# The first token tile's last-stage products, moved in between the four last shared-expert tiles of a transformer-like kernel

## The chip, the cores and the metric

The kernel runs on one core of one Trainium2 chip. The metric is the time of one execution in device microseconds (us); the figure for a kernel is the median over its runs. Chances in this document speak of faster or slower by over 1%, and of no change within 1%.

The core has a matrix engine (PE, also TensorE; its weight loads are listed as PEld), a vector engine (DVE), a scalar engine (ACT), a general engine (POOL) and a queue engine (SP). Each works through its own list of instructions in order, and they wait for one another by counting semaphores. TensorE writes its products into the eight banks of an accumulation memory, `ps[:, 0..7, :]`.

## The reference

The input `x` has 32 batch elements of 32 tokens and 256 channels: 1024 tokens. Two blocks follow each other, each with a residual sum:

```python
x = x + _L0_ffn_ref(_L0_cond_ref(x, itok_B_1_198, W0), ...)     # first block
x = x + _L1_ffn_ref(_L1_cond_ref(x, itok_B_0_7, W1), ...)       # second block
```

- `_L0_cond_ref` and `_L1_cond_ref` mix the 32 tokens of each batch element with a 32x32 matrix that is picked for it (`einsum('bct,bcd->bdt')`). They are called the first and the second mixing here.
- `_L0_ffn_ref` is attention (16 query heads, 4 key heads), then a mixture of experts: each token goes to its best 4 of 32 experts, each expert is silu(x Wg) * (x Wu) Wd of inner width 128, and one shared expert of the same form takes all tokens.
- `_L1_ffn_ref`, the last stage, on z = the mixed tokens:

```python
h = relu(z @ W1 + b1);  alpha = softmax(h @ W2 + b2)            # 256 -> 256 -> 8 weights
vx = einsum('krd,bsd->bskr', V, z)                              # 256 -> 8 x 64
out = einsum('bsk,bskd->bsd', alpha, einsum('kdr,bskr->bskd', U, vx))
```

## The kernel before, in words

**Tiles.** The 1024 tokens are 8 token tiles of 128 (four batch elements each). `h_sb[:, i, :]` holds token tile i of the running sum through the whole kernel. All products are in 32-bit floats; TensorE executes each of them as two matmul records, so that two products of 128x256 are listed as "x4".

**The expert loop.** After attention there are 71 expert tiles, numbered m = 0 to 70: m = 0 to 3 are the shared expert on token tiles 0 to 3, m = 4 to 35 one tile for each expert, m = 36 to 66 overflow tiles for experts with more than 128 tokens, and m = 67 to 70 the shared expert on token tiles 4 to 7. The last four are called the last four shared tiles. A turn m of the loop is, on TensorE: transpose the rows of m + 1 (L1437), gate and up product of m (L1461 or L1467), for an overflow tile the transpose of m - 1 (L1479), down product of m - 2 (L1502). ACT copies the transposes (L673), takes a tanh of the gate (L681) and copies the down product of m - 2 out (L695); DVE makes silu(gate) * up (L951, L958). SP stores each expert tile's result into the DRAM table `expert_out` (L482). The down products of the shared tiles are not stored: DVE adds them straight to `h_sb` (`shared_add`, L1080). In turn m = 69 it adds that of m = 67 and in turn 70 that of m = 68; those of 69 and 70 are added behind the loop.

**Gathering the experts' results.** For every token tile POOL issues four gathers (`pick_up`, L559) from `expert_out`, one for each of the four experts of a token, and DVE adds them with their weights to `h_sb` (`combine`, L1069, four instructions). Token tile 0 draws on the 32 full expert tiles alone, so its gathers and its combine run inside the loop (turns 62 to 65 on DVE). The gathers of token tiles 1 to 7 wait until every expert tile is stored; those of a tile may overwrite the buffers of the tile two before it once that is combined.

**The last stage.** Per token tile i TensorE does, in this order of need: the mixing (`mix_tokens`, L1625, into bank 0, copied by ACT at L765), the hidden product (`hidden_product`, L1635, bank 1, relu by ACT at L772), the low-rank product (`vx_product`, L1653, bank 2 or 3), the weights' product (`alpha_product`, L1644, bank 4), four transposes (`transpose_vx`, L1607, bank 5) and the output product (`low_rank_out`, L1615, bank 6 or 7). DVE and ACT turn the weights' product into the softmax (`softmax_alpha`, L1184 to L1189, and ACT's exponential, L777), DVE scales the low-rank product by it (`scale_vx`, L1195), ACT copies the transposes (L784), and DVE adds the output product to `h_sb` (`finish`, L1201), from where SP stores it.

**The order around the change.** It is written out by hand. On TensorE, behind the last down products: mixing of tile 0; a wait for all shared sums; hidden, low-rank and weights' product of tile 0; eight matmuls on zeros (`keep_warm(WARM_COMBINE)`, L1227, bank 7); mixing of tile 1. Then for i = 1 to 6: hidden(i), low-rank(i), transposes(i - 1), weights(i), mixing(i + 1), output product(i - 1). So the output product of a tile stands between the mixing of a later tile and that tile's hidden product. On DVE, behind the loop: the last two shared sums, then for each i combine(i + 1), softmax(i), scaling(i), finish(i - 1).

Of the kernel before, what the change touches and what calls it, by code (L numbers as in the profile page):

```python
# [7 lines left out]
B, S, H = 32, 32, 256  # L8
TOK = B * S
P = 128  # L10
NT = TOK // P
# [23 lines left out]
WARM_START, WARM_COMBINE = 36, 8  # L35
# [36 lines left out]
def build(nc, x, cond0, cond1, w_cond0, w_cond1, consts, ln1, ln2, wq, wk, wv, wo, gate, bias_e,  # L72
# [6 lines left out]
    with ctx:  # L79
# [291 lines left out]

        logits_at = slice(H, H + E)
# [219 lines left out]
        def _(act):  # L592
# [103 lines left out]

            squares_first(0, 0)
# [62 lines left out]

            def copy_z(i):
                act.wait_ge(z_filled, i + 1)
                if i >= 2:
                    act.wait_ge(vx_filled, i - 1)
                nc.scalar.activation(zT[:, i % 2], ps[:, 0, 0:H].rearrange("p (c t) -> p c t", c=HC), ACT.Copy).then_inc(z_copied, 1)  # L765

            def hidden_relu(i):
                act.wait_ge(hid_filled, i + 1)
                if i >= 2:
                    act.wait_ge(alpha_filled, i - 1)  # L770
                for hc in range(HC):
                    last = nc.scalar.activation(hT[:, i % 2, hc], ps[:, 1, hc * P:(hc + 1) * P], ACT.Relu, bias=b1_sb[:, hc:hc + 1])  # L772
                last.then_inc(hid_ready, 1)

            def alpha_of(i):
                act.wait_ge(alpha_shifted, i + 1)
                nc.scalar.activation(al[:, i % 2, 1], al[:, i % 2, 0], ACT.Exp, accum_out=al[:, i % 2, 3, 1:2]).then_inc(alpha_exp, 1)  # L777

            def copy_vxT(i):
                act.wait_ge(vxT_filled, i + 1)  # L780
                if i >= 2:
                    act.wait_ge(o_filled, i - 1)
                for half in range(2):
                    nc.scalar.activation(vxT[:, i % 2, 2 * half:2 * half + 2],  # L784
                                         ps[:, 5, half * 2 * P:(half + 1) * 2 * P].rearrange("p (m t) -> p m t", t=P),
                                         ACT.Copy).then_inc(vxT_ready, 1)

            act.wait_ge(ld_l1, 16 * LATER_L1)
            copy_z(0)
            hidden_relu(0)  # L790
            for i in range(NT):
                if i:
                    hidden_relu(i)
# [932 lines left out]
```

## Time and profile before

| what | value |
|---|---|
| median of 3 runs | 368.24 us (368.01 to 370.12) |
| the profiled execution's own time | 371.33 us |
| its span in the trace | 369.2 us |
| TensorE busy | 351.4 us, 95% of the span |
| DVE, ACT, POOL busy | 232.2, 141.7, 175.0 us |
| granted TensorE clock, mean | 0.995 of full speed |

The span is what the trace covers; the execution's own time has 2.1 us around it. The profiled execution is 3.1 us above the median of the runs. In the rows further down, times are from the start of the span. A row of a timeline merges neighbouring instructions of one line; its length runs to the modelled end of the last of them, so the next row can begin before it. The start of the next row is the better measure of what the engine's time was taken for.

### The profile page before, as it was taken

The numbers are of one execution on the slowest core, as the hardware profiler recorded it, in microseconds if no ns is written. First come the engines' busy times: TensorE is split into PE (matmuls) and PEld (weight loads), VectorE is DVE, ScalarE is ACT, GpSimd is POOL, SyncE is SP. The second block draws the span as 40 slices with busy tenths as digits, with TensorE's granted clock in tenths as the row PEclk, the third lists the DMA queues.
The fourth block names the chain that finished last, engine by engine and source line by source line (L and its number), as shares of the span: only waits on it lengthen the run. The fifth ranks groups of instructions, "written<-read, shape, count | busy, mean of one in ns | idle before, by whom it ended". The sixth has DMA issues, their size and how long they took to land.

```text
span 369.2 us, 7381 instructions
## 1 busy us (share of the span) xinstructions
PE 351.4 (95%) x2483; PEld 256.6 (70%) x2484; DVE 232.2 (63%) x677; ACT 141.7 (38%) x446; POOL 175.0 (47%) x161
## 2 busy tenths in 40 slices
PE   8999999999999999999986998699999999899996
PEld 3554454544545888888865997699788888578774
DVE  2476568976784865556773667546676455576652
ACT  0610200123043234331153775377677676133331
POOL 1037255957574033333336775235777710677700
PEclk9999999999999999999999999899999999999999
DMA  3965000000006999260003699865777782234410
GB/s 116 295 208 227 1 2 0 2 2 0 2 2 182 287 287 358 74 241 17 28 14 72 149 178 149 168 146 158 206 219 228 188 174 88 74 118 123 128 44 28
DMA packets 28243, 46.03 MB, mean 125 GB/s; under 512 B 6864, under 2 KB 22736, under 8 KB 27312
## 3 DMA queue, kind: packets, MB, share of 16 engines
q1 hardware_dynamic: 22912, 32.65, 27.4%
q0 software_dynamic: 4656, 12.72, 17.2%
q8 instruction: 21, 0.34, 0.4%
q10 hardware_dynamic: 640, 0.20, 0.3%
q14 instruction: 14, 0.11, 0.1%
HBM read 34.93 MB, written 10.62 MB: 123 GB/s over the span
## 4 chain that ended last, share of the span: by engine, by line
PE 83%; DMA 8%; DVE 5%; issue 2%; ACT 1%; POOL 1%; SPq 0%; ACTq 0%; DVEq 0%
PE ps L1274 16%; PE ps L1371 16%; PE ps L1461 8%; PE ps L1502 7%; PE ps L1467 7%; DMA expert_out<-arena 5%; PE ps L1615 4%; PE ps L1307 4%; PE ps L1653 4%; PE ps L1437 4%; PE ps L1353 2%; PE ps L1331 2%; PE ps L1635 2%; PE ps L1625 1%; DMA arena<-normed_tokens,src_i 1%
## 5 line engine op out<-in xcount | busy, mean ns | idle before, releaser
L572 POOL DMA_INDIRECT arena<-normed_tokens,src_i x63 | 61.3, 973 | 40.4 <-PE ps L1437 18.0
L1274 PE MATMUL ps<-xT,arena 128*128 128x512 f32 x160 | 71.2, 597 | 0.2
L536 POOL TENSOR_TENSOR arena<-arena 128x1024 f32<-128x1024 f32 x20 | 47.1, 2357 | 43.6 <-DVEq L859 43.6
L1371 PE MATMUL ps<-arena 128*128 128x256 f32 x256 | 61.9, 387 | 0.0
L1274 PEld LDWEIGHTS ps<-xT,arena 128*128 128x128 f32 x160 | 29.6, 190 | 35.3 <-issue 34.4
L1371 PEld LDWEIGHTS ps<-arena 128*128 128x128 f32 x256 | 46.2, 190 | 5.7 <-issue 0.2
L951 DVE SCALAR_TENSOR_TENSOR arena<-arena,ps 128x128 f32<-128x128 f32 x71 | 20.4, 287 | 46.3 <-ACT arena L681 46.2
L552 POOL TENSOR_SCALAR ring<-iota,rank_k,cst 128x128 f16<-128x128 f16 x28 | 21.8, 793 | 53.8 <-DVE rank_k L937 53.8
L673 ACT ACTIVATE arena<-ps,ln_sb 128x128 f32<-128x128 f32 x142 | 44.1, 367 | 7.0 <-PE ps L1437 6.6
L559 POOL DMA_INDIRECT arena<-expert_out,slot_i x32 | 30.8, 962 | 27.3 <-DMA expert_out<-arena 17.9
L1467 PE MATMUL ps<-arena 128*128 128x128 f32 x256 | 35.1, 281 | 5.2 <-ACT arena L673 5.2
L1502 PE MATMUL ps<-arena 128*128 128x256 f32 (+1 forms) x126 | 38.2, 385 | 0.0
L1467 PEld LDWEIGHTS ps<-arena 128*128 128x128 f32 x256 | 32.0, 196 | 6.0 <-ACT arena L673 5.9
L1461 PE MATMUL ps<-arena 128*128 x124 | 32.4, 384 | 0.2 <-issue 0.2
L695 ACT ACTIVATE arena<-ps 128x256 f32<-128x256 f32 x63 | 24.3, 385 | 19.5 <-PE ps L1502 13.1
L650 ACT ACTIVATE arena<-ps 128x512 f32<-128x512 f32 x32 | 16.5, 602 | 33.3 <-PE ps L1353 33.3
L681 ACT ACTIVATE arena<-ps 128x128 f32<-128x128 f32 x71 | 19.7, 278 | 21.2 <-PE ps L1467 14.3
L1437 PE MATMUL ps<-cst,arena 128*128 128x128 f32 x126 | 24.6, 277 | 2.0 <-DMA arena<-normed_tokens,src_i 2.0
L1437 PEld LDWEIGHTS ps<-cst,arena 128*128 128x128 f32 x126 | 17.3, 142 | 8.2 <-DMA arena<-normed_tokens,src_i 2.6
L1461 PEld LDWEIGHTS ps<-arena 128*128 128x128 f32 x124 | 21.1, 190 | 2.6 <-issue 0.7
L1502 PEld LDWEIGHTS ps<-arena 128*128 128x128 f32 x126 | 19.4, 194 | 2.4 <-issue 0.2
L853 DVE TENSOR_TENSOR arena<-ps,arena 128x1024 f32<-128x1024 f32 x10 | 12.2, 1219 | 10.8 <-PE ps L1274 10.6
(182 smaller groups left out, 525.9 us busy)
## 6 DMA issues: line engine op xcount, KB each, us to landing
expert_out<-arena SPq DMA_DIRECT2D x63, 128.0 KB, 2.9
arena<-wed SPq DMA_DIRECT2D x2, 2048.0 KB, 10.5
arena<-wq SPq DMA_DIRECT2D x2, 1024.0 KB, 10.0
arena<-wo SPq DMA_DIRECT2D x1, 2048.0 KB, 8.0
arena<-weg SPq DMA_DIRECT2D x1, 2048.0 KB, 11.2
arena<-weu SPq DMA_DIRECT2D x1, 2048.0 KB, 17.4
arena<-weg SPq DMA_DIRECT2D x1, 1536.0 KB, 10.7
arena<-weu SPq DMA_DIRECT2D x1, 1536.0 KB, 14.3
```

Source lines behind the costliest of these rows:

```text
L536: nc.gpsimd.tensor_tensor(dst, a, b, ALU.add).then_inc(rope_done, 1)
L552: last = nc.gpsimd.tensor_scalar(ring[:, i % 2, k, :], iota16[:], rank_k[:, i, k:k + 1], cst[:, C_TOK + i:C_TOK + i + 1], ALU.is_equal, AL ...
L559: pool.indirect_dma_start(out=yg[:, i % 2, k, :], out_offset=None, in_=rows, in_offset=bass.IndirectOffsetOnAxis(ap=slot_i[:, i, k:k + 1], ...
L572: pool.indirect_dma_start(out=xg[:, n % XG, :], out_offset=None, in_=xd, in_offset=bass.IndirectOffsetOnAxis(ap=src_i[:, n // E, n % E:n % ...
L673: last = nc.scalar.activation(xgT[:, m % 2, hc, :], ps[:, B_X[m % 2], hc * P:(hc + 1) * P], ACT.Copy, scale=ln2_sb[:, hc:hc + 1])
L695: nc.scalar.activation(ye[:, n % XB, :], ps[:, B_Y[m % 2], 0:H], ACT.Copy).then_inc(y_copied, 1)
L1274: last = nc.tensor.matmul(slot(job)[:, e, :], w, xT[:, hc, c * CW:(c + 1) * CW], start=(hc == 0), stop=(hc == HC - 1))
L1371: last = nc.tensor.matmul(ps[:, B_WO[t % 2], 0:H], oT[:, h, i * P:(i + 1) * P], wo_sb[:, h, :], start=(h == 0), stop=(h == HQ - 1))
L1437: last = nc.tensor.transpose(ps[:, B_X[m % 2], hc * P:(hc + 1) * P], rows[:, hc * P:(hc + 1) * P], ident)
L1461: last = nc.tensor.matmul(y, xgT[:, m % 2, hc, :], wgu_sb[:, e, hc].rearrange("p e m n -> p (e m n)"), start=(hc == 0), stop=(hc == HC - 1))
L1467: last = nc.tensor.matmul(y[:, half * I:(half + 1) * I], w, xgT[:, m % 2, hc, :], start=(hc == 0), stop=(hc == HC - 1))
L1502: nc.tensor.matmul(ps[:, B_Y[m % 2], 0:H], hmT[:, m % 2], w, start=True, stop=True).then_inc(y_filled, 1)
```

## The change

Token tile 0's mixing, hidden, low-rank and weights' products are issued inside the expert loop, one behind each of the last down products there: the mixing in turn m = 67 (`NM - 4`), hidden in 68, low-rank in 69, weights in 70. Since banks 0, 1 and 2 are in use by the loop, this tile's products go to other banks: mixing and weights to 4, hidden and low-rank to 3. ACT's copy of the mixing and its relu are put into turns 68 and 69, and its exponential and the copy of the transposes behind the loop. DVE does softmax and scaling of tile 0 behind the loop, ahead of the last two shared sums, and the combine of tile 1 after those. TensorE, behind the last down product: five matmuls on zeros instead of eight, then the waits for all shared sums, transposes and output product of tile 0, and only then the mixing of tile 1. Everything from the hidden product of tile 2 on is in the order of before.

```diff
-WARM_START, WARM_COMBINE = 36, 8
+WARM_START, WARM_COMBINE = 36, 5
...
+        def z_bank(i):
+            return 4 if i == 0 else 0
+        def hid_bank(i):
+            return 3 if i == 0 else 1
+        def vx_bank(i):
+            return 3 if i == 0 else 2 + i % 2
... ACT, at the end of turn m of the loop:
+                if m == NM - 3:
+                    copy_z(0)
+                if m == NM - 2:
+                    act.wait_ge(ld_l1, 16 * LATER_L1)
+                    hidden_relu(0)
+            alpha_of(0)
+            copy_vxT(0)
+            copy_z(1)
+            for i in range(1, NT):
+                hidden_relu(i)
+                if i > 1:
                     copy_vxT(i - 1)
                 if i + 1 < NT:
                     copy_z(i + 1)
                 alpha_of(i)
... DVE, behind the loop:
+            dve.wait_ge(ld_l1, 16 * LATER_L1)
+            softmax_alpha(0)
+            scale_vx(0)
             for m in range(NM - 2, NM):
                 shared_add(m)
             dve.wait_ge(shared_added, NT)
-            for i in range(NT):
+            for k in range(K):
+                combine(1, k)
+            finish(0)
+            for i in range(1, NT):
                 if i + 1 < NT:
                     for k in range(K):
                         combine(i + 1, k)
                 softmax_alpha(i)
                 scale_vx(i)
-                if i:
+                if i > 1:
                     finish(i - 1)
... TensorE, new waits of tile 0's products:
+    mix_tokens(0):     pe.wait_ge(h_copied, OVER - 1)
+    hidden_product(0): pe.wait_ge(h_copied, OVER)
+    vx_product(0):     pe.wait_ge(hid_ready, 1)
+    vx_product(1):     pe.wait_ge(vx_ready, 1)
... TensorE, at the end of turn m of the loop:
+                if m == NM - 4:
+                    pe.wait_ge(wbd_ready[1], 16 * BT)
+                    mix_tokens(0)
+                if m == NM - 3:
+                    pe.wait_ge(ld_l1, 16 * LATER_L1)
+                    hidden_product(0)
+                if m == NM - 2:
+                    vx_product(0)
+                if m == NM - 1:
+                    alpha_product(0)
             down(NM - 2)
             down(NM - 1)
-            mix_tokens(0)
-            pe.wait_ge(shared_added, NT)
-            hidden_product(0)
-            vx_product(0)
-            alpha_product(0)
             keep_warm(WARM_COMBINE)
+            pe.wait_ge(shared_added, NT)
+            pe.wait_ge(h_made, NM)
+            transpose_vx(0)
+            low_rank_out(0, 0)
+            low_rank_out(0, 1)
             mix_tokens(1)
             for i in range(1, NT - 1):
                 hidden_product(i)
                 vx_product(i)
-                transpose_vx(i - 1)
+                if i > 1:
+                    transpose_vx(i - 1)
                 alpha_product(i)
                 mix_tokens(i + 1)
-                low_rank_out(i - 1, 0)
-                low_rank_out(i - 1, 1)
+                if i > 1:
+                    low_rank_out(i - 1, 0)
+                    low_rank_out(i - 1, 1)
```

The order on TensorE from the last overflow tile's transpose to the second mixing, first before (L1437 transpose of rows, L1467 gate and up, L1502 down, L1625 mixing, L1635 hidden, L1653 low-rank, L1644 weights, L1607 transposes, L1615 output product, L1227 matmuls on zeros):

```order
L1502 MATMUL ps<-wsd_sb,arena 128x256 x3
L1625 MATMUL ps<-wbd,h_sb 128x128 x2
L1635 MATMUL ps<-arena 128x128 x4
L1653 MATMUL ps<-arena 128x512 x2
L1644 MATMUL ps<-arena 128x8 x2
L1227 MATMUL ps<-warm 128x512 x8
L1625 MATMUL ps<-wbd,h_sb 128x128 x2
L1635 MATMUL ps<-arena 128x128 x4
```

And the same place of the changed kernel, where the lines are L1602 mixing, L1456 transpose of rows, L1486 gate and up, L1521 down, L1614 hidden, L1634 low-rank, L1623 weights, L1582 transposes, L1590 output product:

```order
504 L1521 MATMUL ps<-arena 128x256
505 L1602 MATMUL ps<-wbd,h_sb 128x128 x2
506 L1456 MATMUL ps<-cst,xs 128x128 x2
507 L1486 MATMUL ps<-arena,wsg_sb 128x128 x2
508 L1486 MATMUL ps<-arena,wsu_sb 128x128 x2
509 L1519 ISA
510 L1521 MATMUL ps<-arena 128x256
511 L1614 MATMUL ps<-arena 128x128 x4
512 L1456 MATMUL ps<-cst,xs 128x128 x2
```

```order
516 L1634 MATMUL ps<-arena 128x512 x2
517 L1486 MATMUL ps<-arena,wsg_sb 128x128 x2
518 L1486 MATMUL ps<-arena,wsu_sb 128x128 x2
519 L1521 MATMUL ps<-wsd_sb,arena 128x256
520 L1623 MATMUL ps<-arena 128x8 x2
521 L1521 MATMUL ps<-wsd_sb,arena 128x256 x2
522 L1246 MATMUL ps<-warm 128x512 x5
523 L1582 MATMUL ps<-cst,arena 128x128 x4
524 L1590 MATMUL ps<-arena 128x256 x4
525 L1602 MATMUL ps<-wbd,h_sb 128x128 x2
526 L1614 MATMUL ps<-arena 128x128 x4
```

The mixing of tile 0 (row 505) now stands ahead of the down product of the last overflow tile (row 510), the hidden product (row 511) right behind that down product, and the mixing of tile 1 (row 525) behind the output product of tile 0.

DVE in the last turn of the loop and behind it, before (L951, L958 silu(gate) * up, L1080 shared sum, L1069 combine, L1184 to L1189 softmax, L1195 scaling):

```order
L951 SCALAR_TENSOR_TENSOR arena<-arena,ps 128x128
L958 TENSOR_TENSOR arena<-arena,ps 128x128
L1080 SCALAR_TENSOR_TENSOR h_sb<-ps,h_sb 128x256 x3
L1069 SCALAR_TENSOR_TENSOR h_sb<-arena,w,h_sb 128x256 x4
L1184 TENSOR_TENSOR arena<-ps,arena 128x8
```

And now (L1116 shared sum, L844 to L849 softmax, L855 scaling, L1105 combine, L861 finish):

```order
L1116 SCALAR_TENSOR_TENSOR h_sb<-ps,h_sb 128x256
L844 TENSOR_TENSOR arena<-ps,arena 128x8
L845 TENSOR_REDUCE arena<-arena 128x1
L846 TENSOR_SCALAR arena<-arena 128x8
L848 RECIPROCAL arena<-arena 128x1
L849 TENSOR_SCALAR arena<-arena 128x8
L855 TENSOR_TENSOR arena<-ps,arena 128x512
L1116 SCALAR_TENSOR_TENSOR h_sb<-ps,h_sb 128x256 x2
L1105 SCALAR_TENSOR_TENSOR h_sb<-arena,w,h_sb 128x256 x4
L861 TENSOR_TENSOR h_sb<-ps,h_sb 128x256
```

The whole softmax and scaling of tile 0 moved ahead of two of the three shared sums that stood together, and the combine of tile 1 moved behind both.

## Rows read from the trace of the kernel before

**Rows 1.** The page, part 1: busy time of each engine, share of the span
```profile
PE 351.4 (95%) x2483; PEld 256.6 (70%) x2484; DVE 232.2 (63%) x677; ACT 141.7 (38%) x446; POOL 175.0 (47%) x161
```

**Rows 2.** Chain of waits that ended last: start us, us, what was waited for
```profile
320.97 1.67 PE ps L1227 x7
322.64 0.46 PE ps L1625 x4
```

**Rows 3.** Timeline, TensorE, last stage: start, us, what, [idle before <- releaser]
```profile
327.19 0.71 PE L1625 MATMUL ps<-wbd,h_sb 128*128 128x128 f32 x4
...
329.47 1.05 PE L1635 MATMUL ps<-arena 128*128 128x128 f32 x8
...
332.88 0.69 PE L1625 MATMUL ps<-wbd,h_sb 128*128 128x128 f32 x4
```

**Rows 4.** Timeline, POOL: the first gather of tile 1
```profile
315.05 0.95 POOL L559 DMA_INDIRECT arena<-expert_out,slot_i  x1 [17.87 <-DMA expert_out<-arena]
```

**Rows 5.** Timeline, DVE: two shared sums; last part of the combine of tiles 1 and 3
```profile
315.40 0.75 DVE L1080 SCALAR_TENSOR_TENSOR h_sb<-ps,h_sb 128x256 f32<-128x256 f32 x2
...
321.62 0.48 DVE L1069 SCALAR_TENSOR_TENSOR h_sb<-arena,w,h_sb 128x256 f32<-128x256 f32 x1 [0.74 <-DMA arena<-expert_out,slot_i]
...
331.75 0.48 DVE L1069 SCALAR_TENSOR_TENSOR h_sb<-arena,w,h_sb 128x256 f32<-128x256 f32 x1 [0.22 <-DMA arena<-expert_out,slot_i]
```

**Rows 6.** Timeline, TensorE, last turns of the loop and tile 0
```profile
311.50 0.60 PE L1502 MATMUL ps<-arena 128*128 x2
311.93 0.38 PE L1437 MATMUL ps<-cst,xs 128*128 128x128 f32 x2
312.15 0.61 PE L1467 MATMUL ps<-arena,wsg_sb 128*128 128x128 f32 x4
...
313.04 0.60 PE L1502 MATMUL ps<-wsd_sb,arena 128*128 128x256 f32 x2
313.48 0.61 PE L1467 MATMUL ps<-arena,wsg_sb 128*128 128x128 f32 x4
...
315.97 0.67 PE L1502 MATMUL ps<-wsd_sb,arena 128*128 128x256 f32 x2 [0.57 <-DVE h_sb L1080]
...
322.48 0.61 PE L1625 MATMUL ps<-wbd,h_sb 128*128 128x128 f32 x4
323.56 1.16 PE L1635 MATMUL ps<-arena 128*128 128x128 f32 x8 [0.47 <-ACT arena L765]
324.56 1.88 PE L1653 MATMUL ps<-arena 128*128 128x512 f32 x4
```

**Rows 7.** Timeline, ACT: copy of the last expert tile, scaled copy of a transpose, tanh
```profile
312.13 0.38 ACT L695 ACTIVATE arena<-ps 128x256 f32<-128x256 f32 x1 [0.16 <-PE ps L1502]
312.41 0.62 ACT L673 ACTIVATE arena<-ps,ln_sb 128x128 f32<-128x128 f32 x2
313.24 0.28 ACT L681 ACTIVATE arena<-ps 128x128 f32<-128x128 f32 x1 [0.21 <-PE ps L1467]
```

**Rows 8.** Timeline, DVE and TensorE, tile 7 alone: softmax start, scaling; transposes, output product
```profile
360.24 0.17 DVE L1184 TENSOR_TENSOR arena<-ps,arena 128x8 f32<-128x8 f32 x1 [1.79 <-PE ps L1644]
362.11 0.69 DVE L1195 TENSOR_TENSOR arena<-ps,arena 128x512 f32<-128x512 f32 x1 [0.45 <-PE ps L1653]
...
363.58 0.60 PE L1607 MATMUL ps<-cst,arena 128*128 128x128 f32 x4
364.65 1.99 PE L1615 MATMUL ps<-arena 128*128 128x256 f32 x8 [0.47 <-ACT arena L784]
```

**Rows 9.** Timeline, TensorE: two stretches of the expert loop with gaps
```profile
226.85 1.16 PE L1467 MATMUL ps<-arena 128*128 128x128 f32 x8 [1.56 <-ACT arena L673]
...
236.22 2.08 PE L1467 MATMUL ps<-arena 128*128 128x128 f32 x8 [2.92 <-ACT arena L673]
```

**Rows 10.** Stages: us, busy of PE, PEld, DVE, ACT, POOL, granted clock, DMA share, GB/s
```profile
190.00:200.00 10.00, 6.24 (x50) 4.56 (x48) 6.61 (x32) 3.97 (x13) 4.24 (x5) 1.00 0.19 46
236.00:237.00 1.00, 0.78 (x3) 0.78 (x4) 0.60 (x3) 1.00 (x5) 0.00 (x0) 0.50 0.94 122
```

More of the change, by code:

```diff
@@ L1556, in _, with transpose_vx, low_rank_out @@
             project_o(7, {0: [(ranks, 5)], 2: [(transpose_h, 6)], 5: [(route, 6)], 8: [(sources, 4)], 14: [(ranks, 6)]})
+            def transpose_vx(i):
+                pe.wait_ge(vx_ready, i + 1)
+                if i:
+                    pe.wait_ge(vxT_ready, 2 * i)
+                for m in range(KR // P):
+                    last = nc.tensor.transpose(ps[:, 5, m * P:(m + 1) * P], vx[:, i % 2, m * P:(m + 1) * P], ident)
+                last.then_inc(vxT_filled, 1)
+            def low_rank_out(i, half):
+                pe.wait_ge(vxT_ready, 2 * i + half + 1)
+                if i >= 2 and half == 0:
+                    pe.wait_ge(final_ready, i - 1)
+                for m in (2 * half, 2 * half + 1):
+                    last = nc.tensor.matmul(ps[:, 6 + i % 2, 0:H], vxT[:, i % 2, m, :], ut_sb[:, m, :],
+                                            start=(m == 0), stop=(m == KR // P - 1))
+                if half:
+                    last.then_inc(o_filled, 1)
@@ new lines, in mix_tokens @@
+            def mix_tokens(i):
+                pe.wait_ge(combined, i + 1)
+                if i == 0:
+                    pe.wait_ge(h_copied, OVER - 1)
+                else:
+                    pe.wait_ge(z_copied, i)
+                for hc in range(HC):
+                    last = nc.tensor.matmul(ps[:, z_bank(i), hc * P:(hc + 1) * P], h_sb[:, i, hc * P:(hc + 1) * P], wbd[:, 1, i, :],
+                                            start=True, stop=True)
+                last.then_inc(z_filled, 1)
@@ new lines, in hidden_product @@
+            def hidden_product(i):
+                pe.wait_ge(z_copied, i + 1)
+                if i == 0:
+                    pe.wait_ge(h_copied, OVER)
+                else:
+                    pe.wait_ge(hid_ready, i)
+                for hc in range(HC):
+                    for dc in range(HC):
+                        last = nc.tensor.matmul(ps[:, hid_bank(i), hc * P:(hc + 1) * P], w1_sb[:, dc, hc * P:(hc + 1) * P],
+                                                zT[:, i % 2, dc, :], start=(dc == 0), stop=(dc == HC - 1))
+                last.then_inc(hid_filled, 1)
@@ L1599, in _ @@
[L1599 removed]
+            keep_warm(WARM_COMBINE)
+            pe.wait_ge(shared_added, NT)
             pe.wait_ge(h_made, NM)
[L1602 to L1608 removed]
@@ L1610, in low_rank_out @@
-            def low_rank_out(i, half):
-                pe.wait_ge(vxT_ready, 2 * i + half + 1)
-                if i >= 2 and half == 0:
-                    pe.wait_ge(final_ready, i - 1)
-                for m in (2 * half, 2 * half + 1):
-                    last = nc.tensor.matmul(ps[:, 6 + i % 2, 0:H], vxT[:, i % 2, m, :], ut_sb[:, m, :],
-                                            start=(m == 0), stop=(m == KR // P - 1))
-                if half:
-                    last.then_inc(o_filled, 1)
```

153 lines of the change are left out of this document (61 added, 92 removed).

## The prediction
> **What bounds the kernel now.** I read the page's busy times first: TensorE is busy 351.4 of 369.2 us [rows 1]. The reader is to see that almost nothing can be won beside TensorE; what a change of order can win is TensorE's waiting, and what it can lose is more of it. I then read the chain of waits around the end of the expert loop. There eight matmuls on zeros lie on the chain (seven are recorded, 1.67 us) [rows 2]: nothing useful was to be had in that time. The timeline of POOL and DVE says why. The gathers of tile 1 start at 315.05, when the last expert tile is stored [rows 4]; their last part is combined at 321.62 [rows 5], and the mixing of tile 1 follows at 322.48 [rows 6]. Two tiles later the last part is combined at 331.75, so the gathers give a tile every (331.75 - 321.62) / 2 = 5.07 us. TensorE takes longer for a tile: the mixing of tile 2 starts at 327.19, that of tile 3 at 332.88 [rows 3], 5.69 us. From tile 3 on TensorE alone sets the end, with no gap. So the question is one point in time: **when does the hidden product of tile 2 start?** It is at 329.47 now [rows 3], and from there on the order is the same in both kernels.
>
> **How much could be won at all.** The gathers are a floor. Combine of tile 3 ends at 331.75 + 0.48 = 332.23 [rows 5], and its mixing starts at 332.88 [rows 3]. If TensorE had all of tile 0 done for nothing, the mixing of tile 3 could come at 332.3 at best, 0.6 us earlier, and only if the gathers start no later than now. They do start later: the mixing of tile 0 now stands ahead of the down product of the last overflow tile, whose stored result the gathers wait for. It costs 0.46 [rows 2], so the floor moves to 332.75. What is left to win is 0.1 us.
>
> **The walk through the change,** in the profiled execution's times. Lengths, from starts of neighbouring rows [rows 6]: transposes of a tile's rows 312.15 - 311.93 = 0.22, gate and up 313.04 - 312.15 = 0.89, down 313.48 - 313.04 = 0.44, hidden product behind a wait 324.56 - 323.56 = 1.00. The down product's row is 0.60 long where its step is 0.44, so a row ends 0.16 after its step: the low-rank product is 1.88 - 0.16 = 1.72. Hidden, low-rank, transposes and weights of tile 2 take 332.88 - 329.47 = 3.41 [rows 3], of which the transposes (four of the mixing's shape) are 0.46, so the weights' product is 3.41 - 0.89 - 1.72 - 0.46 = 0.34.
> - *Mixing of tile 0.* What follows moves by 0.46: the last expert tile's down product from 311.50 to 311.96, its copy from 312.13 to 312.59 [rows 6, 7], its store, and on POOL's queue every gather, from 315.05 to 315.51. Its combine needed the last part at 321.62; now 322.08.
> - *Hidden product of tile 0.* TensorE is free for it at 311.93 + 0.46 = 312.39. ACT copies the mixing only behind that expert tile's copy. The next instruction starts 0.28 behind such a copy (312.41 - 312.13), a copy is 0.38 long [rows 7], and 0.06 passes to TensorE: 312.59 + 0.28 + 0.38 + 0.06 = 313.31. **TensorE waits 0.92.** Behind it stand the transpose, gate and down products of the shared tiles, and nobody fills in.
> - *Low-rank product.* Hidden 1.00, transposes 0.22, gate and up 0.89, down 0.44: free at 315.86. It may not write bank 3 before the relu has read it, and that relu stands on ACT behind the tanh of m = 69, which starts 313.24 - 312.15 = 1.09 behind its gate product [rows 6, 7], at 314.53 + 1.09 = 315.62. I give the tanh a step of 0.28 - 0.10 = 0.18, the relu 0.62 like the equal pair in rows 7, and 0.06: 316.48. **It waits 0.62.**
> - *Last turn.* The low-rank product ends at 318.20, where gate and up of m = 70 begin; they began at 313.48 [rows 6]: 4.72 later. From here the old chain over tanh, product and shared sum repeats: the last down product at 315.97 + 4.72 = 320.69. The down products of 68 and 69 and the weights' product (1.22) fit in front of it.
> - *DVE.* The shared sum of m = 68 starts at 315.40 + 4.72 = 320.12. Softmax and scaling of tile 0 follow 0.33 later, half the step of the pair [rows 5]. For tile 7 they take 362.11 - 360.24 - 0.45 of waiting = 1.42, and 0.69 [rows 8]: 322.56. Then the last two shared sums, 0.75: 323.31. **TensorE's transposes wait for those sums,** till 323.38. It was done with the last down product at 321.13, and five matmuls on zeros (1.67 / 7 = 0.24 each [rows 2]) take it to 322.33: 1.05 idle, 2.25 without useful work. Three matmuls fewer give nothing back, as the wait is longer than the five.
> - *Output product of tile 0.* From transposes to it 364.65 - 363.58 = 1.07 [rows 8], itself 1.99 - 0.16 = 1.83: mixing of tile 1 at 326.28. The combine of tile 1 starts at 323.31 on DVE and takes four times 0.48 to 0.51: 325.3. It is hidden, by 1.0 us; POOL's gathers of tile 3, which wait for it, were due at 315.51 + 8 x 1.25 = 325.5, so that queue isn't held up (1.25 being a quarter of 5.07).
> - *Tiles 1 and 2.* Mixing to hidden product is 323.56 - 322.48 = 1.08 [rows 6]; it is paid for tile 1 as before. Then hidden 1.00, low-rank 1.72, weights 0.34, and mixing of tile 2 at 330.42. **A cover is gone here:** the output product of tile 0 stood between this mixing and the hidden product of tile 2, so the copy cost nothing; now the full 1.08 passes. Hidden product of tile 2 at 331.50.
>
> The sum: the mixing of tile 1 is 326.28 - 322.48 = 3.80 later; from it to the hidden product of tile 2 it was 6.99 and is 5.22, 1.77 less, since transposes and output product of tile 0 are gone from it and one uncovered copy has come. 3.80 - 1.77 = **+2.0 us**. Behind that, finish(0) and the combine of tile 2 on DVE end near 328.7, before its mixing; from tile 3 on the gathers are 2 us ahead of need. The lateness is kept to the end.
>
> The new banks cost nothing in themselves: DVE's copies that free banks 4 and 3 belong to turns 66 and 67 and stand on its list ahead of products for which TensorE waits anyway.
>
> **A rule against the rows.** The rows say that the loop's last turns hold no idle TensorE time to fill: between 311.93 and 313.48 each step starts as the last ends [rows 6]. Of the same matter the Trainium skill's page Perfetto Trace Analysis, section Optimization Strategy, says that a kernel whose most-contended engine changes over time may gain from interleaving its regimes; by that rule this change would be a gain, up to the floor of the gathers, which is rival A below. Here TensorE is the contended engine on both sides, so I don't follow it.
>
> **The rivals.**
> - *A, not slower:* the moved products do find their inputs in time, TensorE works on without the three waits, and DVE's late shared sums don't hold it. Then the floor of the gathers decides: 368.24 - 0.1 = 368.1 us. It needs ACT and DVE to be ahead of their lists; for it speaks that ACT is busy 141.7 us only [rows 1], against it that its list is in order and the copy sits behind the very tile that TensorE has just finished. 13 in 100.
> - *B, slower:* the clock falls. After a gap of 2.92 us the clock was 0.50 and a pair of gate products took 2.08 instead of 1.16 [rows 9, 10]; that is the level of 1.2 GHz against 2.4. Two such groups of lost time are about 2 x 0.9 = 1.8 us. It decides if the pause at the transposes grows, or if several pauses between 312 and 332 count together: 370.2 + 1.8 = 372.0. Against it: a gap of 1.56 didn't do it [rows 9], and ten us with TensorE busy for 6.24 kept 1.00 [rows 10], while my pauses are 1.05 at most with matmuls between. 12 in 100. The Trainium skill's TensorE: Matmul & The Clock Gate, Part 1, says that the gate halves the clock once the engine has been idle; that is what rows 10 show, and it speaks against cutting the matmuls on zeros.
> - *C, the waits are half as long:* the steps between engines overlap better than I laid them end to end, and the shared sums come sooner: +1.0, 369.2. 15 in 100.
>
> **The numbers.** My forecast holds 60 in 100. Against the profiled execution (own time 371.33, span 369.2, 2.1 around it) it means a span near 371.2; the median is 3.1 below that execution's own time, and I take the difference to hold for the median: 368.24 + 2.0 = 370.2 us, its own range 369.3 to 371.3. With A and C the low end is 367.9, with half of B and the spread of the three runs above their median (370.12) the high end is 372.0. A difference within 1%, 3.7 us, counts as no change. Above 371.9: most of B and a little of the forecast's tail, 0.11. Below 364.6: only by something that I don't see, 0.02. The rest, 0.87.
>
> **What would show it.** In the changed kernel's timeline: a gap of 0.9 ahead of the first hidden product (L1614) and of 0.6 ahead of the first low-rank product (L1634), both with ACT named; about 1 us of gap between the matmuls on zeros and the first transposes (L1582), DVE's shared sum (L1116) named; mixing of tile 1 (L1602) 10.8 us behind the first gather, where it is 7.4 now; hidden product of tile 2 directly behind an ACT copy; a granted clock of 1.00 throughout; 5.67 us per tile from tile 3 on. It would be wrong if the first two gaps are missing, if the transposes don't wait for the sums, or if the clock's row falls there.

## The result and the profile after

The changed kernel takes 371.73 us (median of 9 runs, 370.89 to 372.70) where the kernel before takes 368.85 beside it (9 runs, 367.19 to 370.60). The ratio is **1.0059, 95% interval 1.0034 to 1.0083**: slower by 0.6%, some 2.2 us, within the 1% that counted as no change. The two medians alone are 2.9 us apart; the ratio is the figure with an interval, and it is used here. Forecast were +2.0 us and 370.2 (367.9 to 372.0). The 371.73 lies near the top of that range and above the forecast's own part of it (369.3 to 371.3), partly because the kernel before is 0.6 slower beside it than in its three first runs (368.24).

A single execution says little of 2 us here: the expert loop far ahead of the change loses a different time at each execution (below): the stretch compared here starts between 306.61 and 308.95 in the thirteen profiled executions. The spans of the two kernels, 369.2 and 369.6 us, differ by 0.4 only, as the changed kernel's stretch happened to start 2.23 earlier. So I also compare one stretch of the traces. **The end stretch** runs from the start of the gate product of m = 67, the last instruction that the change doesn't touch, to the start of the last output product. TensorE's rows at its two ends, in the kernel before:

```profile
308.95 0.61 PE L1467 MATMUL ps<-arena,wsg_sb 128*128 128x128 f32 x4
...
364.65 1.99 PE L1615 MATMUL ps<-arena 128*128 128x256 f32 x8 [0.47 <-ACT arena L784]
```

That is 55.70 us. The same engine's timeline in the changed kernel, with what stands between (start, length, instruction; in brackets idle time before it and what ended it):

```profile
306.72 0.61 PE L1486 MATMUL ps<-arena,wsg_sb 128*128 128x128 f32 x4
...
309.72 0.60 PE L1521 MATMUL ps<-arena 128*128 x2
311.11 1.13 PE L1614 MATMUL ps<-arena 128*128 128x128 f32 x8 [0.80 <-issue]
...
313.19 0.60 PE L1521 MATMUL ps<-wsd_sb,arena 128*128 128x256 f32 x2
314.32 1.96 PE L1634 MATMUL ps<-arena 128*128 128x512 f32 x4 [0.54 <-ACT arena L718]
316.11 0.61 PE L1486 MATMUL ps<-arena,wsg_sb 128*128 128x128 f32 x4
...
319.33 1.03 PE L1246 MATMUL ps<-warm 128*128 128x512 bf16 x4
321.45 0.66 PE L1582 MATMUL ps<-cst,arena 128*128 128x128 f32 x4 [1.09 <-DVE h_sb L1116]
322.58 1.99 PE L1590 MATMUL ps<-arena 128*128 128x256 f32 x8 [0.47 <-ACT arena L730]
324.41 0.61 PE L1602 MATMUL ps<-wbd,h_sb 128*128 128x128 f32 x4
...
328.57 0.69 PE L1602 MATMUL ps<-wbd,h_sb 128*128 128x128 f32 x4
329.73 1.16 PE L1614 MATMUL ps<-arena 128*128 128x128 f32 x8 [0.47 <-ACT arena L710]
...
333.25 0.69 PE L1602 MATMUL ps<-wbd,h_sb 128*128 128x128 f32 x4
...
365.02 1.99 PE L1590 MATMUL ps<-arena 128*128 128x256 f32 x8 [0.47 <-ACT arena L730]
```

58.30 us: **2.60 longer**. The brackets are what to read: the hidden product waits for ACT's copy of the mixing (the row puts it down to "issue"; on ACT's timeline that copy runs from 310.63 to 311.01, right behind the copy of the last expert tile, though the mixing had been issued at 308.16), the low-rank product for its relu, the transposes for DVE's shared sums. The mixing of tile 1 comes 17.69 behind the start of the stretch, where it came 13.53 behind it [rows 6]; the hidden product of tile 2 waits behind its mixing, where it didn't [rows 3]; from the mixing of tile 3 (333.25 here, 26.53 behind the start; 23.93 before) to the end both kernels run alike, 31.77 in either.

DVE and POOL of the changed kernel in the same place (rows of before in [rows 4, 5]):

```profile
318.37 0.15 DVE L844 TENSOR_TENSOR arena<-ps,arena 128x8 f32<-128x8 f32 x1
...
318.76 0.45 DVE L846 TENSOR_SCALAR arena<-arena 128x8 f32<-128x8 f32 x1
...
320.04 0.69 DVE L855 TENSOR_TENSOR arena<-ps,arena 128x512 f32<-128x512 f32 x1
320.65 0.74 DVE L1116 SCALAR_TENSOR_TENSOR h_sb<-ps,h_sb 128x256 f32<-128x256 f32 x2
321.43 2.09 DVE L1105 SCALAR_TENSOR_TENSOR h_sb<-arena,w,h_sb 128x256 f32<-128x256 f32 x4
```

```profile
313.27 0.94 POOL L568 DMA_INDIRECT arena<-expert_out,slot_i  x1 [18.24 <-DMA expert_out<-arena]
...
323.79 0.94 POOL L568 DMA_INDIRECT arena<-expert_out,slot_i  x1 [0.82 <-DVE h_sb L1105]
```

The four parts of tile 1's combine run without a gap: the data had long come, DVE was late. Tile 3's first gather then waited for that combine: it stands 0.82 behind the gather before it, where 0.30 is usual.

### The profile page after: what moved, and what is told of

Read it like the earlier page. It is cut to its first block, busy times and chain, and to the rows that moved or that the text cites. A ratio compares the mean times of both kernels' runs of the same rounds, so it can differ in the third digit from the quotient of the medians.

```text
span 369.6 us, 7378 instructions
## 1 busy us (share of the span) xinstructions
PE 352.6 (95%) x2480; PEld 256.4 (69%) x2481; DVE 231.6 (63%) x677; ACT 140.7 (38%) x446; POOL 175.0 (47%) x161
## 4 chain that ended last, share of the span: by engine, by line
PE 81%; DMA 8%; DVE 6%; issue 2%; ACT 2%; ACTq 0%; DVEq 0%
PE ps L1293 16%; PE ps L1390 16%; PE ps L1480 8%; DMA expert_out<-arena 7%; PE ps L1521 5%; PE ps L1486 5%; PE ps L1590 4%; PE ps L1634 4%; PE ps L1326 4%; PE ps L1456 3%; PE ps L1246 3%; PE ps L1372 2%; PE ps L1614 2%; PE ps L1350 2%; PE ps L1602 1%
## 5 line engine op out<-in xcount | busy, mean ns | idle before, releaser
L1486 PE MATMUL ps<-arena 128*128 128x128 f32 x256 | 35.5, 283 | 2.6 <-ACT arena L682 2.5
L1521 PE MATMUL ps<-arena 128*128 128x256 f32 (+1 forms) x126 | 37.7, 381 | 0.0
L1486 PEld LDWEIGHTS ps<-arena 128*128 128x128 f32 x256 | 31.9, 196 | 4.3 <-ACT arena L682 4.2
L1456 PE MATMUL ps<-cst,arena 128*128 128x128 f32 x126 | 24.6, 279 | 1.5 <-DMA arena<-normed_tokens,src_i 1.5
L1456 PEld LDWEIGHTS ps<-cst,arena 128*128 128x128 f32 x126 | 17.5, 144 | 7.4 <-DMA arena<-normed_tokens,src_i 1.9
L1521 PEld LDWEIGHTS ps<-arena 128*128 128x128 f32 x126 | 19.2, 191 | 2.4 <-issue 0.2
```

The lines of the kernel that those rows point to most:

```text
L1456: last = nc.tensor.transpose(ps[:, B_X[m % 2], hc * P:(hc + 1) * P], rows[:, hc * P:(hc + 1) * P], ident)
L1486: last = nc.tensor.matmul(y[:, half * I:(half + 1) * I], w, xgT[:, m % 2, hc, :], start=(hc == 0), stop=(hc == HC - 1))
L1521: nc.tensor.matmul(ps[:, B_Y[m % 2], 0:H], hmT[:, m % 2], w, start=True, stop=True).then_inc(y_filled, 1)
```

## The experiments

Each version was timed beside the kernel before, and one execution of it was profiled. The first gather does not lie at the same place in each, since 2.9 to 3.6 us pass from the start of ACT's copy of the last expert tile to it; so the table gives that too. The ratios come from all runs, the other columns from the one profiled execution. Times in us, from the start of the stretch.

| version | end stretch | first gather | mixing of tile 1 | of tile 2 | of tile 3 | ratio to before (95%) |
|---|---|---|---|---|---|---|
| before | 55.70 | 6.10 | 13.53 | 18.24 | 23.93 | 1 |
| changed | 58.30 | 6.55 | 17.69 | 21.85 | 26.53 | 1.0059 (1.0034 to 1.0083) |
| E1 eight zeros | 58.28 | 6.53 | 17.67 | 21.83 | 26.51 | 1.0068 (1.0042 to 1.0094) |
| E2 late wait | 57.71 | 6.53 | 17.08 | 21.24 | 25.92 | 1.0049 (1.0024 to 1.0074) |
| E3 early products, old tail | 58.01 | 6.55 | 15.35 | 20.57 | 26.24 | 1.0055 (1.0028 to 1.0082) |
| E4 one turn later | 55.45 | 6.54 | 14.20 | 18.91 | 23.66 | 0.9964 (0.9940 to 0.9987) |
| E5 new tail only | 58.82 | 6.71 | 18.21 | 22.37 | 27.05 | 1.0071 (1.0048 to 1.0093) |
| E6 banks only | 57.16 | 6.28 | 14.57 | 19.72 | 25.39 | 1.0047 (1.0030 to 1.0063) |
| E7 low-rank first | 55.98 | 6.28 | 15.37 | 19.53 | 24.21 | 0.9993 (0.9972 to 1.0015) |
| E8 no zeros, late wait | 55.49 | 6.65 | 13.76 | 18.79 | 23.70 | 0.9983 (0.9963 to 1.0003) |
| E9 banks, three zeros | 56.08 | 6.10 | 13.49 | 18.64 | 24.31 | 1.0015 (0.9995 to 1.0035) |
| E10 before, five zeros | 56.10 | 6.51 | 13.65 | 18.64 | 24.33 | 0.9996 (0.9976 to 1.0017) |
| E11 one turn later, no zeros | 55.79 | 6.82 | 14.00 | 19.06 | 24.00 | 0.9984 (0.9961 to 1.0007) |

**E1, the changed kernel with eight matmuls on zeros again.**

```diff
-WARM_START, WARM_COMBINE = 36, 5
+WARM_START, WARM_COMBINE = 36, 8
```

> The end stretch is measured from the start of the gate product of m = 67 to the start of the last output product: 55.70 us in the kernel before, 58.30 in the changed one. Theory (the waits): the changed kernel with eight matmuls on zeros again keeps 58.30 within 0.1, since TensorE waits 1.09 us behind the five for the shared sums and three more take 0.6 of it. Rival (fewer zeros, a slower clock or a colder array behind them): the stretch falls by 0.5 or more towards 55.70.

Measured 58.28: no difference. Timeline of TensorE, the row of the transposes in this version:

```profile
321.96 0.66 PE L1582 MATMUL ps<-cst,arena 128*128 128x128 f32 x4 [0.44 <-DVE h_sb L1116]
```

The wait went from 1.09 to 0.44, the transposes start at the same place. Giving up three zeros neither cost nor gained.

**E2, the changed kernel with TensorE's wait for the shared sums behind tile 0's output product.**

```diff
             keep_warm(WARM_COMBINE)
-            pe.wait_ge(shared_added, NT)
             pe.wait_ge(h_made, NM)
             transpose_vx(0)
             low_rank_out(0, 0)
             low_rank_out(0, 1)
+            pe.wait_ge(shared_added, NT)
             mix_tokens(1)
```

> TensorE's wait for all shared sums moved from ahead of tile 0's transposes to behind its output product. Theory (the shared sums sit between the scaling and the transposes): the transposes start 0.6 to 0.75 us earlier, as soon as DVE has scaled the low-rank product, and the end stretch falls from 58.30 to 57.6 or 57.7; tile 1's combine then ends just before its mixing. Rival (tile 1's combine, late on DVE, is what binds): the mixing of tile 1 stays where it is and the stretch stays at 58.3.

Measured 57.71, 0.59 shorter. Timeline of TensorE:

```profile
322.37 0.63 PE L1582 MATMUL ps<-cst,arena 128*128 128x128 f32 x4 [0.51 <-DVE arena L855]
```

The transposes now wait for the scaling (L855) and no longer for the sums: these are a term of the loss, of 0.6. The ratio, 1.0049, is too near the changed kernel's 1.0059 to show it by itself.

**E3, the early products with the order of before behind the loop.**

```diff
-            transpose_vx(0)
-            low_rank_out(0, 0)
-            low_rank_out(0, 1)
             mix_tokens(1)
             for i in range(1, NT - 1):
                 hidden_product(i)
                 vx_product(i)
-                if i > 1:
-                    transpose_vx(i - 1)
+                transpose_vx(i - 1)
...
DVE:
-            softmax_alpha(0)
-            scale_vx(0)
             for m in range(NM - 2, NM):
                 shared_add(m)
... (eight zeros; then combine of tile 1, softmax, scaling, as before)
```

> Tile 0's four products stay inside the loop, everything behind the last down product is in the order of the kernel before (eight zeros; shared sums, combine of tile 1, softmax and scaling on DVE; mixing of tile 1 first, the output product of tile 0 behind the mixing of tile 2). Theory (waits in both parts): about 57.7, some 2.0 above before, as the waits of 0.9, 0.6 and 0.3 in the loop remain, the combine of tile 1 comes behind the late last down product, and the low-rank product of tile 1 has to wait for bank 3. Rival R1 (the early products are harmless, the new order behind the loop costs it all): 55.7. Rival R2 (only the early products cost): 58.3 as in the changed kernel.

Measured 58.01: 2.31 above before, near what I expected, and 0.29 below the changed kernel. Timeline of TensorE:

```profile
322.35 0.68 PE L1595 MATMUL ps<-wbd,h_sb 128*128 128x128 f32 x4 [1.07 <-DVE h_sb L1103]
...
324.98 1.95 PE L1627 MATMUL ps<-arena 128*128 128x512 f32 x4 [0.31 <-DVE arena L853]
```

The mixing of tile 1 waits for a combine that could begin only behind the late last shared sum, and the low-rank product of tile 1 waits for bank 3. With their banks, the early products lose 2.31 also without the new order behind them.

**E5, the other half alone: the products behind the loop, the new order behind them** (in the new banks).

```diff
             down(NM - 1)
+            mix_tokens(0)
+            hidden_product(0)
+            vx_product(0)
+            alpha_product(0)
             keep_warm(WARM_COMBINE)
...
DVE:
-            softmax_alpha(0)
-            scale_vx(0)
             for m in range(NM - 2, NM):
                 shared_add(m)
+            softmax_alpha(0)
+            scale_vx(0)
```

> The other half alone: tile 0's four products behind the last down product as before, and only the order behind them as in the changed kernel (softmax and scaling of tile 0 on DVE, then tile 1's combine; five zeros, tile 0's transposes and output product on TensorE, then tile 1's mixing). The end stretch is 55.70 before, 58.30 changed, 58.01 with the early products and the old order behind them. Theory (TensorE meets the softmax of tile 0 uncovered, and the later mixings lose the output product that covered their copies): 57.2 to 57.7, with a wait of 1.0 or more ahead of the transposes. Rival (the late end of the loop is all, the new tail is harmless): 56.0, as the two halves would add up to 2.6.

Measured 58.82, above my range by 1.1. Timeline of TensorE:

```profile
317.27 1.96 PE L1632 MATMUL ps<-arena 128*128 128x512 f32 x4 [0.87 <-ACT arena L718]
...
321.90 0.63 PE L1580 MATMUL ps<-cst,arena 128*128 128x128 f32 x4 [1.24 <-DVE arena L853]
```

The second wait is the expected one. The first, 0.87 for the relu, comes with bank 3 and I had left it out; it is most of the 1.1. The new order without the bank's waits wasn't run. The rival falls: the halves alone cost 2.31 and 3.12, together 2.60. They don't add up. With the new order in place, moving the products early takes 0.52 off (58.82 to 58.30); with the products early, the new order adds 0.29 (58.01 to 58.30). The traces show different waits for the two halves: in E3 the mixing of tile 1 waits for a combine behind late shared sums, in E5 the transposes wait for the scaling alone, as the last shared sum starts at 314.34 there, long before.

**E6 and E9, the kernel before with only tile 0's banks changed; with eight and with three zeros.**

```diff
-    mixing, tile 0: ps[:, 0, ...]      hidden: ps[:, 1, ...]      low-rank: ps[:, 2, ...]
+    mixing, tile 0: ps[:, 4, ...]      hidden: ps[:, 3, ...]      low-rank: ps[:, 3, ...]
-                if i >= 2:
-                    pe.wait_ge(vx_ready, i - 1)
+                if i == 0:
+                    pe.wait_ge(hid_ready, 1)
+                else:
+                    pe.wait_ge(vx_ready, max(i - 1, 1))
... and in E9:
-WARM_START, WARM_COMBINE = 36, 8
+WARM_START, WARM_COMBINE = 36, 3
```

> The kernel before with only tile 0's banks changed: mixing to bank 4, hidden and low-rank product to bank 3, and the waits that this needs (tile 0's low-rank product for its relu, tile 1's for tile 0's scaling, since both are in bank 3). Theory (a bank costs only the waits it brings): tile 0's low-rank product waits for its relu about 0.7, which the time till the gathers hides; tile 1's waits 0.3 to 0.4 for the scaling, of which 0.3 stays: the end stretch is 55.9 to 56.1. Rival (banks 3 and 4 are slow in themselves or clash with their neighbours): products in them take longer than 1.72 and 0.89, the stretch is 56.5 or more.

Measured 57.16, 1.46 above before, far from the 0.2 to 0.4 I gave. Timeline of TensorE in E6:

```profile
318.58 1.96 PE L1655 MATMUL ps<-arena 128*128 128x512 f32 x4 [0.81 <-ACT arena L772]
320.38 0.51 PE L1644 MATMUL ps<-arena 128*128 128x8 f32 x4
320.74 1.89 PE L1227 MATMUL ps<-warm 128*128 128x512 bf16 x8
322.46 0.61 PE L1625 MATMUL ps<-wbd,h_sb 128*128 128x128 f32 x4
323.54 1.16 PE L1635 MATMUL ps<-arena 128*128 128x128 f32 x8 [0.47 <-ACT arena L765]
325.02 1.95 PE L1655 MATMUL ps<-arena 128*128 128x512 f32 x4 [0.31 <-DVE arena L1195]
```

The low-rank products are 1.96 and 1.95 long where 1.88 is usual, too little to cost 1.46, and bank 3 in itself is not slow: in E7 the same product stands in it with no wait ahead and takes 1.88. But the eight zeros stand behind the waiting product like work, and the mixing of tile 1 starts when they end, 1.04 later than before. I had taken them for slack. E9 tests that:

> The kernel before with tile 0's banks changed, and three matmuls on zeros instead of eight. With eight the end stretch was 57.16, 1.46 above before, where 0.2 to 0.4 were expected: the wait for the relu pushed the eight zeros, and they the mixing of tile 1 (14.57 behind the start of the stretch instead of 13.53), though its tokens were combined by then. Theory (matmuls on zeros are work of fixed length, not slack; the banks themselves cost two waits only): with five fewer the mixing of tile 1 comes at 13.5, the low-rank product of tile 1 waits 0.3 for bank 3, and the stretch is 55.9 to 56.2. Rival (the banks are what costs): it stays near 57.1.

Measured 56.08, mixing of tile 1 at 13.49 as in the kernel before. Confirmed: of the 1.46, 1.08 goes with five of the zeros, and the 0.38 that is left is the wait for bank 3 with its longer first product.

**E10, the kernel before with five zeros.**

```diff
-WARM_START, WARM_COMBINE = 36, 8
+WARM_START, WARM_COMBINE = 36, 5
```

> The kernel before with five matmuls on zeros instead of eight and nothing else. Theory (the gathers set the mixing of tile 2): the mixing of tile 1 comes 0.2 to 0.4 earlier, that of tile 2 waits longer for its combine, and the end stretch behind the first gather is 49.5 to 49.6 as before (55.70 - 6.10); the granted clock stays 1.00. Rival (the zeros keep the clock, or cost time): a clock below 1.00 between 320 and 330, or a stretch shorter by 0.3 or more at the same first gather.

Measured 56.10 with the first gather at 6.51: 49.59 from the first gather, against 49.60 before. The mixing of tile 1 came 7.14 behind the first gather instead of 7.43. The time didn't change (0.9996). In the kernel before the gathers set the mixing of tile 2: the last part of its combine waited for its data and ended at 327.13, and the mixing followed at 327.19 [rows 3]. Three zeros fewer change nothing there. DVE in the kernel before:

```profile
326.65 0.48 DVE L1069 SCALAR_TENSOR_TENSOR h_sb<-arena,w,h_sb 128x256 f32<-128x256 f32 x1 [0.34 <-DMA arena<-expert_out,slot_i]
```

**E4, the products one turn later, weights ahead of low-rank.** The loss being waits for ACT, I moved each product to where its input is ready:

```diff
-                if m == NM - 4:
+                if m == NM - 3:
                     pe.wait_ge(wbd_ready[1], 16 * BT)
                     mix_tokens(0)
-                if m == NM - 3:
+                if m == NM - 2:
                     pe.wait_ge(ld_l1, 16 * LATER_L1)
                     hidden_product(0)
-                if m == NM - 2:
-                    vx_product(0)
                 if m == NM - 1:
                     alpha_product(0)
+                    vx_product(0)
```

> The changed kernel with tile 0's mixing and hidden product one turn later (behind the down products of m = 66 and 67) and weights, then low-rank product behind that of m = 68. Theory (the loss is waits for ACT, and the gathers are the floor): the copy and the relu are done when TensorE comes, no wait over 0.1 in the loop, the gathers are not delayed, the softmax of tile 0 runs during its low-rank product, the output product is over before tile 1's last part is combined; the mixings of tiles 2 and 3 are then tied to the gathers, and the stretch is 55.1 (floor: before minus 0.6), that is 3.2 below the changed kernel and 0.5 below the one before. Rival (products between the last shared tiles cost more than their own time, by banks or by the changing shapes): 56.5 or more.

Measured 55.45, 2.85 below the changed kernel, and over all runs **0.9964 of the kernel before (0.9940 to 0.9987)**: faster than the changed kernel, and by less than 1% than the one before. Timeline of TensorE:

```profile
309.91 0.61 PE L1602 MATMUL ps<-wbd,h_sb 128*128 128x128 f32 x4
...
311.90 1.05 PE L1614 MATMUL ps<-arena 128*128 128x128 f32 x8
...
314.12 0.51 PE L1623 MATMUL ps<-arena 128*128 128x8 f32 x4
314.48 1.96 PE L1634 MATMUL ps<-arena 128*128 128x512 f32 x4
...
318.23 0.60 PE L1582 MATMUL ps<-cst,arena 128*128 128x128 f32 x4
319.30 1.99 PE L1590 MATMUL ps<-arena 128*128 128x256 f32 x8 [0.47 <-ACT arena L730]
321.13 0.61 PE L1602 MATMUL ps<-wbd,h_sb 128*128 128x128 f32 x4
...
325.84 0.71 PE L1602 MATMUL ps<-wbd,h_sb 128*128 128x128 f32 x4 [0.41 <-DVE h_sb L1105]
```

No bracket up to the transposes: TensorE waits for none of the four products' inputs here. The bracket on the mixing of tile 2 is the gathers' floor, as DVE's last part of that combine waited for its data:

```profile
325.30 0.48 DVE L1105 SCALAR_TENSOR_TENSOR h_sb<-arena,w,h_sb 128x256 f32<-128x256 f32 x1 [0.84 <-DMA arena<-expert_out,slot_i]
```

The gain is 0.25 in this execution and not the expected 0.6, as the first gather came at 6.54 instead of 6.10, though ACT's copy ahead of it was not later than before (3.18 behind the start in both). From the first gather it is 48.91 against 49.60: 0.69 less. The remedy on the other side, ACT's copy one turn earlier on its list with TensorE's products left in place, wasn't run.

**E7, the same with the low-rank product ahead of the weights.**

```diff
                 if m == NM - 1:
-                    alpha_product(0)
                     vx_product(0)
+                    alpha_product(0)
```

> The version one turn later, with the low-rank product ahead of the weights' product in the last turn instead of behind it. Its end stretch is 55.45 with weights first. Theory (what TensorE gives DVE first sets when the scaling is done): the softmax starts 1.7 us later and no longer runs beside the low-rank product, the transposes wait for it about 1 us, the mixing of tile 1 comes 1.0 to 1.2 later, and the stretch is 56.0 to 56.3 (less than the delay, as 0.4 to 0.5 of waiting for the gathers is taken up by it). Rival (the gathers alone set the end there): 55.4.

Measured 55.98; from the first gather 49.70, so the whole gain of the trace is gone, and the ratio is 0.9993 (0.9972 to 1.0015), not different from 1. So E4 needs both its steps: the later turn takes 2.32 off the changed kernel (58.30 to 55.98), the waits of 0.95 and 0.69 being 1.64 of it, the rest not separated; weights first takes off another 0.53. The transposes wait again:

```profile
319.33 0.66 PE L1582 MATMUL ps<-cst,arena 128*128 128x128 f32 x4 [0.95 <-DVE h_sb L1116]
```

**E8 and E11, one turn later without zeros;** E8 with the late wait of E2 too.

```diff
-WARM_START, WARM_COMBINE = 36, 5
+WARM_START, WARM_COMBINE = 36, 0
... in E8 also:
-            pe.wait_ge(shared_added, NT)
             pe.wait_ge(h_made, NM)
             transpose_vx(0)
             low_rank_out(0, 0)
             low_rank_out(0, 1)
+            pe.wait_ge(shared_added, NT)
             mix_tokens(1)
```

> The version one turn later without any matmuls on zeros and with the wait for the shared sums behind tile 0's output product. Theory (the gathers are the floor): the transposes and the output product of tile 0 start 0.9 earlier, the mixing of tile 1 then waits for its combine, the mixings of tiles 2 and 3 follow the gathers as before, and the end stretch is 48.9 behind the first gather, as in the version with five zeros (55.45 - 6.54): 55.0 if the first gather comes 6.1 behind the start of the stretch, 55.4 if 6.5. The granted clock stays 1.00 though TensorE now has only real work there. Rival 1 (there is more to win): 54.8 or less at the same first gather. Rival 2 (without zeros the clock falls): products at twice their length somewhere between the last down product and the mixing of tile 2, 56.5 or more.

> The version one turn later without matmuls on zeros, its wait for the shared sums where the changed kernel has it. Theory (floor of the gathers): the transposes wait for the shared sums 0.4 to 0.6 instead of running behind the zeros, the mixing of tile 1 is up to 0.4 earlier, that of tile 2 waits for its combine, and the end stretch is 48.9 behind the first gather; over all runs it beats the kernel before by 0.1 to 0.4%. Rival (without zeros the clock falls behind the gap): products at twice their length, and no gain over the kernel before.

Measured 55.49 and 55.79. From the first gather these are 48.84 and 48.97, with five zeros 48.91: three versions with tile 1's mixing at 13.76 to 14.20, one end. So the gathers are the floor. In E11 the transposes waited 0.65 for the shared sums. The stages of E11 (us; busy time of TensorE, its weight loads, DVE, ACT, POOL; granted clock; DMA share, GB/s) show the clock whole without any zeros:

```profile
312.00:318.00 6.00, 6.00 (x37) 4.69 (x35) 3.23 (x12) 1.83 (x8) 2.75 (x3) 1.00 0.22 62
318.00:324.00 6.00, 4.40 (x26) 3.41 (x26) 3.77 (x10) 1.04 (x3) 4.48 (x6) 1.00 0.37 113
324.00:330.00 6.00, 4.84 (x25) 3.12 (x24) 3.51 (x11) 1.82 (x7) 4.48 (x6) 1.00 0.39 109
```

The ratios of E8 and E11, 0.9983 and 0.9984, are not clear of 1 by their intervals; that they differ from E4's is not shown either. E11's expected gain of 0.1 to 0.4% over all runs is thus not shown. As the three versions have the same end behind the first gather, E4's 0.36% may be large by chance: 0.69 us of the trace would be 0.2%.

## Why the prediction was right

It forecast +2.0 us by a walk from row to row; measured were 2.2 (0.0059 x 368.85, interval 1.3 to 3.1) over all runs and 2.60 in the trace. That 2.0 and 2.2 lie so close is partly luck, as the interval is 1.8 wide and the walk was 0.6 short of the trace. The mechanism is what the traces bear out, point by point:

- *Mixing of tile 0 ahead of the last overflow tile's down product, 0.46:* ACT's copy of that tile moved by 0.45, from 3.18 to 3.63 behind the start, and the first gather from 6.10 to 6.55. But the second is chance: in the four versions with the late copy the gather came at 6.53 to 6.55, in the nine with the early one at 6.10 to 6.82, 6.44 on average. The delay is real for the copy; for the gathers it is 0.1 on average, within their scatter. The gathers' delay isn't in the 2.60, as the data of tile 1 had come before DVE got to them; the mixing's own length on TensorE is, in the 4.86 of the last turn.
- *Hidden product waits 0.92:* 311.11 - 309.72 - 0.44 = 0.95. *Low-rank product waits 0.62:* 314.32 - 313.19 - 0.44 = 0.69. E4 has neither, with the same products. The row names "issue" for the first, where I had said ACT would be named.
- *Last turn 4.72 later:* its gate product is 9.39 behind the start of the stretch (316.11 - 306.72), before 4.53 (313.48 [rows 6]): 4.86.
- *Transposes wait for the shared sums, 1.05 idle:* 1.09, releaser L1116. They start at 14.73 against 14.43 in my walk, 0.30 later, of which 0.25 is the softmax: 1.67 from its start to the scaling (318.37, 320.04), where tile 7 gave me 1.42 [rows 8]. One of its instructions took 0.45.
- *Mixing of tile 1 3.80 later:* 17.69 - 13.53 = 4.16. *Fewer zeros give nothing back:* E1.
- *One uncovered copy at tile 2:* shown, 329.73 - 328.57 = 1.16, where I gave 1.08. I also let the hidden product behind that wait go at its short length; with it the first product is 0.1 longer. Softmax, waits and these two make the 0.6 that my sum was short of the trace.
- *Combine of tile 1 hidden, by 1.0:* it ends at 323.52, the mixing starts at 324.41, 0.9. *POOL's queue not held up:* wrong, the gather came 0.52 later than its usual step (0.82 where 0.30 is usual). It would have been due 16.55 behind the start, as in my walk, but the combine ended 0.45 later than there, and 0.27 more passed from its end to the gather, which I had put at nothing. It cost nothing: the mixings of tiles 2 and 3 wait for no combine in the changed kernel. The 1.25 between gathers is what POOL's rows show; a quarter of 5.07, which I gave for it, is 1.27.

The rivals. A (nothing waits, the floor of the gathers decides) didn't happen here, but its floor is right: I put the most that could be won at 0.6, and E4, E8 and E11 win 0.63 to 0.76 from the first gather. My remark against interleaving, that the loop's last turns hold no idle time to fill, was too quick. The time to fill is not in the loop but ahead of tile 1's mixing; E4 fills it. The Trainium skill's page Perfetto Trace Analysis, section Optimization Strategy, says that a kernel whose most-contended engine changes over time may gain from interleaving its regimes. E4 agrees, once the inputs were ready: 0.36% (0.13 to 0.60); the changed kernel with the same products, at +0.6%, does not. B (the clock falls) is refuted for this place: every version kept 1.00 in the end stretch, also E8 and E11 with no zeros at all. C (half the waits) is refuted: they came at full length. The sentence that the banks cost nothing in themselves is right (E6, E9), yet each of the waits that they bring is dear where rigid work stands behind it.

## What to carry to other kernels

Moving products into a busy engine's earlier turns gains only if each one's input is finished when its turn comes; the engine works in order, so a wait of 0.9 us for a copy delays everything behind it, and one turn more between product and consumer turned a loss of 0.6% into none (E7); with the weights' product first as well, 0.4% was won (E4). Issue first what the other engines need longest (here the weights' product, with a softmax behind it). Count what covered a copy in the old order, and which other stream (here the gathers) sets the floor, before hoping for the moved time.

## What the runs showed of the hardware

- Matmuls on zeros that fill a wait are not elastic: with a wait of 0.81 ahead of them, eight pushed the next product by 1.04 (E6), three by nothing (E9: 13.49 against 13.53).
- The same gaps at the same place of the program can leave the clock whole or halve it. Near 200 us both kernels wait 1.48 for a gather and then about 0.71 for a copy. Before, the gate products behind that took 1.16 us at full clock; in the changed kernel, whose code is the same up to there, 2.08, with the granted clock at 0.50, the level of 1.2 GHz. First a stage of before, then the same of the changed kernel:

```profile
201.00:202.00 1.00, 0.53 (x5) 0.25 (x3) 0.47 (x2) 0.84 (x3) 0.70 (x2) 1.00 0.46 135
```

```profile
201.00:202.00 1.00, 1.00 (x7) 1.00 (x6) 0.00 (x0) 0.00 (x0) 0.69 (x2) 0.50 0.55 160
```

  Before is the exception: of the thirteen profiled executions it alone kept the clock there, and had its own spell at 0.50 near 237 [rows 10]; the other twelve, E10 among them, which differs from before only far behind this place, fell to 0.50 between 199 and 207 and kept 1.00 at 236. So my evidence against rival B, that the ten us from 190 on kept their clock, was one execution's.
- From the start of ACT's copy of the last expert tile to the first gather passed 2.91 or 2.92 us in all four versions with the late copy, and 2.92 to 3.64 in the nine with the early one. What makes the difference stays open.
